# Layer coefficients on GpSimd and ScalarE, list codes ahead of the node search, in a four-layer graph network

### What is the reference?

```python
def _L0_gnn_ref(x, edge_index, W1r, W1i, b1r, b1i, t1r, t1i, ...):
    order = jnp.lexsort((nbr, nodes))          # nodes = [src, dst], nbr = [dst, src]
    nbrs = nbr[order].reshape(N, deg)
    h = x.astype(jnp.complex64)
    h = _layer(h, nbrs, W1r, W1i, b1r, b1i, t1r, t1i, eb1r, eb1i)
    h = _layer(h, nbrs, W2r, W2i, b2r, b2i, t2r, t2i, eb2r, eb2i)
    return h.real

def _layer(h, nbrs, Wr, Wi, br, bi, tr, ti, ebr, ebi):
    h = _crelu(h @ W.T + b)
    w = _evolution_row(deg, tr, ti)            # sin, cos, exp, sqrt of the scalars t
    out = w[0] * h
    for k in range(deg):
        out = out + w[1 + k] * h[nbrs[:, k]]
    return out + (ebr + 1j * ebi)

x = _layernorm(x + _L0_gnn_ref(...)); x = _layernorm(x + _L1_gnn_ref(...))
x = _layernorm(x + _L2_gnn_ref(...)); x = _layernorm(x + _L3_gnn_ref(...))
```

### What does the change do?

The scalar arithmetic of the coefficients moves from VectorE's program to GpSimd's, each step waiting for the one before; two fused operations become two steps each. The 14 scaled identity matrices are made by ScalarE, behind the first layer's products, and TensorE waits for all 14 ahead of the sort's first turn. On SyncE the load of the neighbour chunks is issued ahead of the load of `node_last`. On VectorE the comparison of neighbouring nodes and the codes come ahead of the search, which uses T1 in place of T4; the rest of the restarts comes behind it.

```diff
@@ sync
+            sp.wait_ge(neighbours_stored, 16)
+            sp.dma_start(chunk_nbr[0:MP, :]...).then_inc(chunks_loaded, 16)
             sp.wait_ge(nodes_stored, 16)
             sp.dma_start(node_last[1:P, :], ...).then_inc(last_loaded, 16)
-            sp.wait_ge(neighbours_stored, 16)
-            sp.dma_start(chunk_nbr[0:MP, :]...).then_inc(chunks_loaded, 16)
@@ gpsimd
+            def pool_do(ins):
+                pool_steps[0] += 1
+                ins.then_inc(pool_step, 1)
+                pool.wait_ge(pool_step, pool_steps[0])
+            pool.wait_ge(loaded["t"], 64)
+            pool_do(pool.tensor_scalar(s_(ARG), tv[:, 0:2], root, None, ALU.mult))
...
+            pool.tensor_copy(s_(TMP), s_(B_)).then_inc(args_ready, 1)
+            pool.wait_ge(funcs_ready, 3)
...
+            pool.tensor_scalar(s_(MAG + 2), s_(EX4), -0.5 / root, 0.5 / root, ALU.mult, ALU.add).then_inc(args_ready, 1)
+            pool.wait_ge(funcs_ready, 4)
+            pool_do(pool.tensor_tensor(s_(W0R), s_(SIN + 2), s_(CH), ALU.mult))
...
+            pool.nop().then_inc(coefs_known, 1)
@@ tensor
-            pe.wait_ge(coef_ready, 1)
+            pe.wait_ge(coef_ready, 14)
@@ scalar, behind the first layer's products
+            act.wait_ge(coefs_known, 1)
+            for l in range(2):
+                for c, w in enumerate((W1R, W1I, TMP + 2, W1R, W0R, W0I, TMP)):
+                    act.activation(coef[l][:, c, :], ident[:, :], ACT.Copy, scale=sc[:, w + l:w + l + 1]).then_inc(coef_ready, 1)
@@ vector
-            dve.wait_ge(loaded["t"], 64)
-            step(dve.tensor_scalar(s_(ARG), tv[:, 0:2], root, None, ALU.mult))
...
             dve.wait_ge(loaded["edges"], 32)
             make_keys()
...
-            dve.wait_ge(funcs_ready, 3)
...
-                    step(dve.tensor_scalar(coef[l][:, c, :], ident[:, :], sc[:, w + l:w + l + 1], None, ALU.mult))
-            dve.memset(above[:, :], 0).then_inc(coef_ready, 1)
+            step(dve.memset(above[:, :], 0))
@@ vector, behind the sort
-            row_tests = T4[:, :].rearrange("p (t f) -> p t f", f=P)
+            row_tests = T1[:, :].rearrange("p (t f) -> p t f", f=P)
-            (search of the first nodes: 4 operations, then looking)
-            dve.wait_ge(last_loaded, 16)
             dve.tensor_tensor(keep_f[:, 1:SF], node_f[:, 1:SF], node_f[:, 0:SF - 1], ALU.is_equal)
-            dve.tensor_tensor(keep_f[:, 0:1], node_f[:, 0:1], node_last[:, :], ALU.is_equal)
-            dve.tensor_scalar(restart_f, keep_f, -NEG, NEG, ALU.mult, ALU.add).then_inc(list_ready, 1)
             dve.wait_ge(chunks_loaded, 16)
             (codes: 6 operations, codes_ready)
+            (search of the first nodes: 4 operations, then looking)
+            dve.wait_ge(last_loaded, 16)
+            dve.tensor_tensor(keep_f[:, 0:1], node_f[:, 0:1], node_last[:, :], ALU.is_equal)
+            dve.tensor_scalar(restart_f, keep_f, -NEG, NEG, ALU.mult, ALU.add).then_inc(list_ready, 1)
             dve.wait_ge(neighbours_stored, 16)
             dve.wait_ge(nodes_stored, 16)
             dve.wait_ge(starts_stored, 32)
```

More of the change, by code:

```diff
@@ L352, in gnn_kernel @@
         dve_step = sem("dve_step")
+        pool_step, coefs_known = sem("pool_step"), sem("coefs_known")
         keys_sorted, keys_turned, uppers_held = sem("keys_sorted"), sem("keys_turned"), sem("uppers_held")
@@ L458, in _ @@
             sp.dma_start(first_dram, firsts[:, :]).then_inc(firsts_stored, 16)
+            sp.wait_ge(neighbours_stored, 16)
+            sp.dma_start(chunk_nbr[0:MP, :].rearrange("p (t e) -> p t e", t=MT),
+                         m_dram[0:CHUNKS0 * CE].rearrange("(t p e) -> p t e", p=MP, e=CE)).then_inc(chunks_loaded, 16)
             sp.wait_ge(nodes_stored, 16)
@@ L461, in _ @@
                          allow_slow_non_contiguous=True).then_inc(last_loaded, 16)
-            sp.wait_ge(neighbours_stored, 16)
-            sp.dma_start(chunk_nbr[0:MP, :].rearrange("p (t e) -> p t e", t=MT),
-                         m_dram[0:CHUNKS0 * CE].rearrange("(t p e) -> p t e", p=MP, e=CE)).then_inc(chunks_loaded, 16)
             sp.wait_ge(list_ready, 3)
@@ L606, in _, with s_ @@
             pool.tensor_copy(iota_bf[:, :], iota_f[:, :]).then_inc(consts_ready, 1)
+            pool_steps = [0]
+            def pool_do(ins):
+                pool_steps[0] += 1
+                ins.then_inc(pool_step, 1)
+                pool.wait_ge(pool_step, pool_steps[0])
+            def s_(c, n=2):
+                return sc[:, c:c + n]
+            root = float(LEAVES) ** 0.5
+            pool.wait_ge(loaded["t"], 64)
+            pool_do(pool.tensor_scalar(s_(ARG), tv[:, 0:2], root, None, ALU.mult))
@@ new lines, in _ @@
+            pool_do(pool.tensor_scalar(s_(ARG + 2), s_(ARG), PI / 2, None, ALU.add))
+            pool_do(pool.tensor_scalar(s_(B_), tv[:, 2:4], root, None, ALU.mult))
+            pool_do(pool.tensor_scalar(s_(TMP, 4), s_(ARG, 4), 1.0 / (2 * PI), None, ALU.mult))
+            pool_do(pool.tensor_copy(sci[:, :], s_(TMP, 4)))
+            pool_do(pool.tensor_copy(s_(TMP, 4), sci[:, :]))
+            pool_do(pool.tensor_scalar(s_(MAG, 4), s_(TMP, 4), TWO_PI_HI, None, ALU.mult))
+            pool_do(pool.tensor_tensor(s_(ARG, 4), s_(ARG, 4), s_(MAG, 4), ALU.subtract))
@@ new lines, in _ @@
+            pool_do(pool.tensor_scalar(s_(MAG, 4), s_(TMP, 4), TWO_PI_LO, None, ALU.mult))
+            pool_do(pool.tensor_tensor(s_(ARG, 4), s_(ARG, 4), s_(MAG, 4), ALU.subtract))
+            pool_do(pool.tensor_scalar(s_(TMP, 4), s_(ARG, 4), PI, -2 * PI, ALU.is_gt, ALU.mult))
+            pool_do(pool.tensor_tensor(s_(ARG, 4), s_(ARG, 4), s_(TMP, 4), ALU.add))
+            pool_do(pool.tensor_scalar(s_(TMP, 4), s_(ARG, 4), -PI, 2 * PI, ALU.is_lt, ALU.mult))
+            pool_do(pool.tensor_tensor(s_(ARG, 4), s_(ARG, 4), s_(TMP, 4), ALU.add))
@@ new lines, in _ @@
+            pool_do(pool.tensor_scalar(s_(ARG, 4), s_(ARG, 4), 3.1415925, -3.1415925, ALU.min, ALU.max))
+            pool_do(pool.tensor_scalar(s_(POSB), s_(B_), 0.0, None, ALU.is_gt))
+            pool_do(pool.tensor_scalar(s_(NEGB), s_(B_), 0.0, None, ALU.is_lt))
+            pool_do(pool.tensor_tensor(s_(SGN), s_(POSB), s_(NEGB), ALU.subtract))
+            pool_do(pool.tensor_tensor(s_(ABSB), s_(SGN), s_(B_), ALU.mult))
+            pool.tensor_copy(s_(TMP), s_(B_)).then_inc(args_ready, 1)
@@ new lines, in _ @@
+            pool.wait_ge(funcs_ready, 3)
+            pool_do(pool.tensor_scalar(s_(CH), s_(EX2), 0.5, 0.5, ALU.mult, ALU.add))
+            pool_do(pool.tensor_scalar(s_(SH), s_(EX2), -0.5, 0.5, ALU.mult, ALU.add))
+            pool_do(pool.tensor_tensor(s_(SH), s_(SH), s_(SGN), ALU.mult))
+            pool_do(pool.tensor_scalar(s_(MAG), s_(EX4), -0.5, 0.5, ALU.mult, ALU.add))
+            pool.tensor_scalar(s_(MAG + 2), s_(EX4), -0.5 / root, 0.5 / root, ALU.mult, ALU.add).then_inc(args_ready, 1)
@@ new lines, in _ @@
+            pool.wait_ge(funcs_ready, 4)
+            pool_do(pool.tensor_tensor(s_(W0R), s_(SIN + 2), s_(CH), ALU.mult))
+            pool_do(pool.tensor_tensor(s_(W0R), s_(W0R), s_(MAG), ALU.add))
+            pool_do(pool.tensor_tensor(s_(W0I), s_(SIN), s_(SH), ALU.mult))
+            pool_do(pool.tensor_scalar(s_(W0I), s_(W0I), -1.0, None, ALU.mult))
+            pool_do(pool.tensor_tensor(s_(W1R), s_(SIN + 2), s_(SH), ALU.mult))
+            pool_do(pool.tensor_tensor(s_(TMP), s_(MAG + 2), s_(NEGB), ALU.mult))
@@ new lines, in _ @@
+            pool_do(pool.tensor_scalar(s_(W1R), s_(W1R), 1.0 / root, None, ALU.mult))
+            pool_do(pool.tensor_tensor(s_(W1R), s_(W1R), s_(TMP), ALU.add))
+            pool_do(pool.tensor_tensor(s_(W1I), s_(SIN), s_(CH), ALU.mult))
+            pool_do(pool.tensor_tensor(s_(TMP), s_(MAG + 2), s_(POSB), ALU.mult))
+            pool_do(pool.tensor_scalar(s_(W1I), s_(W1I), -1.0 / root, None, ALU.mult))
+            pool_do(pool.tensor_tensor(s_(W1I), s_(W1I), s_(TMP), ALU.subtract))
+            pool_do(pool.tensor_scalar(s_(TMP), s_(W0I), -1.0, None, ALU.mult))
@@ L609, in _ @@
+            pool_do(pool.tensor_scalar(s_(TMP + 2), s_(W1I), -1.0, None, ALU.mult))
+            pool.nop().then_inc(coefs_known, 1)
             pool.wait_ge(firsts_stored, 16)
@@ L1371, in step @@
                 dve.wait_ge(dve_step, steps[0])
-            def s_(c, n=2):
-                return sc[:, c:c + n]
-            root = float(LEAVES) ** 0.5
-            dve.wait_ge(loaded["t"], 64)
-            step(dve.tensor_scalar(s_(ARG), tv[:, 0:2], root, None, ALU.mult))
[L1380 to L1397, removed]
             dve.wait_ge(loaded["edges"], 32)
@@ L1640, in _ @@
             dve.tensor_scalar(first_cols[:, :], ones[:, :], node_f[:, 0:1], None, ALU.mult).then_inc(firsts_ready, 1)
-            row_tests = T4[:, :].rearrange("p (t f) -> p t f", f=P)
+            row_tests = T1[:, :].rearrange("p (t f) -> p t f", f=P)
             def nodes_of(width):
```

(13 more changed lines are left out.)

### What did one profiled run look like?

One profiled execution on the slowest core, in us unless ns is written; L12 is line 12 of the kernel. 1 busy time (PEld: TensorE's weight loads), 2 busy tenths in 40 slices (PEclk: granted clock), 3 DMA queues, 4 the chain that ended last, 5 costly groups with the idle time before them and its releaser, 6 DMA issues.

```text
span 3012.7 us, 43859 instructions
## 1 busy us (share of the span) xinstructions
PE 1973.6 (66%) x15969; PEld 1452.5 (48%) x15969; DVE 2323.8 (77%) x4243; ACT 701.8 (23%) x1392; POOL 1235.6 (41%) x1034
## 2 busy tenths in 40 slices
PE   3664999998979663333333333333368499989992
PEld 2543555555546442332323322222346398889882
DVE  7888655214999848888888888888643999999994
ACT  2212344101037310111111111111113244434440
POOL 0002000230004017777777777777763000007993
PEclk8885999997989855555555555555568699999996
DMA  2001211141311014555555555455530000000001
GB/s 47 0 1 44 79 78 77 50 177 65 154 39 45 8 43 136 155 149 155 148 148 151 150 149 155 143 150 146 148 95 6 1 2 2 2 2 24 2 2 43
DMA packets 156714, 238.73 MB, mean 79 GB/s; under 512 B 68034, under 2 KB 85076, under 8 KB 154125
## 3 DMA queue, kind: packets, MB, share of 16 engines
q10 hardware_dynamic: 58176, 105.93, 10.9%
q0 software_dynamic: 32576, 59.60, 8.3%
q1 hardware_dynamic: 65805, 71.03, 7.0%
HBM read 152.80 MB, written 83.65 MB: 78 GB/s over the span
## 4 chain that ended last, share of the span: by engine, by line
PE 36%; POOL 29%; DVE 17%; issue 12%; DMA 4%; ACT 1%; POOLq 0%; SPq 0%; ACTq 0%; DVEq 0%
POOL shared L629 21%; POOL T L657 8%; PE bank L814 7%; PE bank L1076 5%; PE bank L1069 4%; PE bank L938 4%; PE bank L817 3%; DVE sort_memory L1527 3%; DVE sort_memory L1528 2%; PE bank L790 2%; DMA shared<-table,idx 2%; PE bank L713 2%; PE bank L715 1%; DMA idx<-m_dram 1%; PE bank L1052 1%
## 5 line engine op out<-in xcount | busy, mean ns | idle before, releaser
L629 POOL DMA_INDIRECT shared<-table,idx x808 | 814.0, 1007 | 407.9 <-issue 236.8
L897 PE MATMUL bank<-ident,shared 128*128 128x128 f32 x808 | 225.2, 434 | 666.6 <-DMA shared<-table,idx 666.6
L657 POOL DMA_INDIRECT T<-row_scan,last_row x50 | 259.8, 5196 | 727.8 <-DMA row_scan<-T 713.2
L897 PEld LDWEIGHTS bank<-ident,shared 128*128 128x128 f32 x808 | 144.5, 217 | 747.2 <-DMA shared<-table,idx 743.4
L1803 DVE TENSOR_TENSOR_SCAN shared<-shared,bank 128x512 f32<-128x512 f32 x202 | 258.5, 1280 | 171.1 <-PE bank L897 106.0
L1076 PE MATMUL bank<-shared,R 128*128 128x216 f32 (+1 forms) x1500 | 344.3, 360 | 0.0
L1256 ACT ACTIVATE shared<-bank 128x512 f32<-128x512 f32 x202 | 120.7, 597 | 944.8 <-PE bank L905 943.2
L2023 DVE TENSOR_TENSOR R<-R,doubled_memory 99x1368 bf16<-99x1368 bf16 x350 | 300.5, 859 | 0.0
L1069 PE MATMUL bank<-R 99*128 99x75 bf16 x6300 | 279.7, 200 | 24.8 <-issue 14.4
L1069 PEld LDWEIGHTS bank<-R 99*128 99x128 bf16 x6300 | 256.2, 99 | 73.8 <-issue 47.7
L1352 ACT ACTIVATE shared<-bank 128x450 f32<-128x450 f32 x350 | 195.9, 563 | 297.7 <-PE bank L1069 296.2
(11 more groups left out here) (370 smaller groups left out, 3132.8 us busy)
## 6 DMA issues: line engine op xcount, KB each, us to landing
shared<-restart_max ACTq DMA_DIRECT2D x202, 256.0 KB, 3.7
scan<-shared ACTq DMA_DIRECT2D x202, 256.0 KB, 3.3
shared<-count_dram SPq DMA_DIRECT2D x10, 2812.5 KB, 9.8
count_dram<-shared SPq DMA_DIRECT2D x7, 2812.5 KB, 8.5
shared<-table,idx POOLq DMA_INDIRECT x808, 3.4
idx<-m_dram SPq DMA_DIRECT2D x202, 2.0 KB
T<-keep_rows SPq DMA_DIRECT2D x2, 1575.0 KB, 6.9
row_scan<-T SPq DMA_DIRECT2D x12, 256.0 KB, 3.5
```

The source lines that it names most:

```text
L629: pool.indirect_dma_start(rows[:, s, j, :], None, table_dram, bass.IndirectOffsetOnAxis(ap=idx[s][:, j:j + 1], axis=0))\
L657: pool.indirect_dma_start(whole_rows[:, t, :], None, row_scan, bass.IndirectOffsetOnAxis(ap=last_row[:, t:t + 1], axis=0))\
L897: mm = pe.transpose(bank[s][:, j:512:4], rows[:, s, j, :], ident[:, :])
```

### What were the times without the change?

| | |
|---|---|
| median of 3 runs | 3013.02 us (3009.45 to 3013.31) |
| profiled execution | 3014.52 us, its span 3012.7 us |
| VectorE busy | 2323.8 us (77% of the span) |
| TensorE busy | 1973.6 us (66%) |
| GpSimd busy | 1235.6 us (41%) |
| ScalarE busy | 701.8 us (23%) |
| last three products of the first layer copied by ScalarE (L1121) | from 41.98 us, 1.21 us |
| first turn of the sort's keys on TensorE (L743) | at 66.68 us |
| neighbour list's store to DRAM (L454) | issued at 262.23 us, landed 2.6 us later |
| restarts made by VectorE (L1660) | from 273.51 us, 0.69 us |
| codes made by VectorE (L1664 to L1670) | from 274.12 us to 277.53 us |

### What was predicted before the run?

VectorE was taken as the limit, sorting alone with all later stages starting from its list. From 3013.0 us, 16.5 came off for the earlier sort and 2.7 was added for the list: 2999.2 us, range 2992 to 3006.

### Did it help?

The edit hardly moved the run time (-0.45%).

The changed kernel takes 2997.72 us (median of 8 runs, 2991.27 to 3005.78) against 3012.65 us for the kernel before in the same comparison. The ratio is 0.9955 with a 95% interval of 0.994 to 0.997, which is 9 to 18 us less.

The account below looks back on a forecast made before the run.

Parts of the forecast that it names:

- The size of the start: Ahead of the sort on VectorE: edges land near 8 us, the sort starts near 12.9, 16.5 us earlier.
- The 4.8 us of keys and signs: VectorE between the edges' landing and the sort: keys, signs and clearing the table take about 4.8 us.
- What the list's order gives back: Between sort and first one-hot: ScalarE and the stores still wait for later restarts, one-hots at 285.5 instead of 282.80, losing 2.7 us.
- the coefficients ready by 47.5 us: ScalarE ends the first layer at 43.2, adds 14 copies; TensorE is free by 47.5, ahead of first transposes about 50.
- GpSimd's steps as 0.3 us each: GpSimd's forty small coefficient steps take about 0.3 us each and fit ahead of ScalarE's copies.
- the way to no gain that the forecast named: GpSimd's dependent steps take 1.3 us each, square root 25 us later, kernel 3017.5 us; chance of slower 0.03.

### Why was the prediction right in its total, and which of its terms were off?

The forecast was 2999 us in a range of 2992 to 3006; the kernel took 2997.72. Moments below are from the start of each profiled execution.

| kernel | sort starts | sort ends | from there to first one-hot | first one-hot | ratio of time to before |
|---|---|---|---|---|---|
| before | 29.4 | 260.1 | 22.7 | 282.8 | 1 |
| the change | 16.2 | 245.6 | 24.5 | 270.1 | 0.9955 (0.994 to 0.997) |
| coefficients moved, list as before | 16.1 | 245.6 | 22.8 | 268.45 | 0.996 (0.9946 to 0.9974) |
| list's order alone | 29.2 | 259.5 | 24.5 | 284.0 | 1.0014 (1.0004 to 1.0023) |
| the change, restarts ahead of the search | 16.1 | 246.2 | 20.1 | 266.3 | 0.996 (0.9947 to 0.9973) |
| the change, 14 clearings ahead of the sort | 32.8 | 263.3 | 24.2 | 287.5 | 1.0015 (1.0006 to 1.0025) |

**The main cause.** The gain is the sort's earlier start. Before, VectorE made the coefficients' arguments, scalars and 14 scaled matrices ahead of the sort, and began by waiting for four scalars that land at 12.7 us. With that work on GpSimd and ScalarE the sort starts 13.2 us earlier. The change of the coefficients alone took the ratio to 0.996. With the sort held back by work that computes nothing, until 3.4 us behind its old start, the ratio was 1.0015. The kernel's time follows the first one-hot as far as its spread lets one see: from the first one-hot to the end the six profiled executions took from 2722.0 to 2729.9 us, the kernel before the longest.

**The size of the start was wrong.** The forecast let the edge lists land near 8 us, worked out from bytes moved per slice, and so the sort start near 12.9 us, a gain of 16.5 us. The lists land at 11.2 us and the sort starts at 16.2: the term is 13.2 us. The 4.8 us of keys and signs between the two was right (11.21 to 16.17 is 4.96). The likely reason, which no run isolates: the bytes of a slice don't tell whose they are, and the node features' transfer, issued at 3.72 us, ran beside the edge lists.

**What the list's order gives back was right in kind, and 1 us too large.** The forecast saw that ScalarE still waits for the restarts ahead of the turned codes, and the one-hots for the restarts' stores, and put the loss at 2.7 us; it is 1.75 (24.49 less 22.74). Most of the difference lies in the restarts: the forecast had them made 20.7 us behind the sort's end, and they were made 19.9 us behind it. With the order alone changed the kernel was slower, by 1 to 7 us. With the restarts moved ahead of the search the stretch fell to 20.1 us, which shows that the wait for them is the loss, and that codes ahead of the search need not be one.

**Two smaller parts.** The forecast had the coefficients ready by 47.5 us, ahead of a first turn near 50; they were ready at 46.4 and the turn came at 53.5. It took GpSimd's steps as 0.3 us each. For the most part beside the sort, the 20 steps ahead of ScalarE's sine took 8.4 us, 0.42 us from one to the next, and the five ahead of its square root 2.75 us, 0.55 from one to the next; so the root came 3.8 us later than before (25.77 against 21.99). With VectorE clearing a buffer in place of sorting it came at 22.01. The slack held the delay: before, ScalarE stood idle for 4.3 us up to 32.4 until its bias vectors were loaded, and after the change for 0.6 us, up to 32.2. The last 14 steps ended at 33.90, and the last coefficient was 7.1 us early. So the way to no gain that the forecast named, steps of 1.3 us on GpSimd, did not come about.

**What the sum left out, and where luck helped.** The start gave 3.3 us less than forecast, the list's order lost 0.95 us less, and the sort, whose length the forecast left as it was, took 1.2 us less. No run isolates why; in the six profiled executions it took between 229.4 and 230.7 us. Together the first one-hot came 12.7 us earlier, where the forecast has 13.8. From 3013.0 us that makes 3000.3, still in the range. That the median came within 2 us of the forecast is in part luck: the errors of the two terms had opposite signs, and the time moved by a little more than the first one-hot, 15 us in medians (the interval of 9 to 18 us holds 12.7 too) and 14.6 between the two profiled executions. Of the latter, 2.6 us arose between 590 and 747 us, in a stretch that the change does not touch; in the other stretches behind the first one-hot the differences went both ways and nearly cancelled. Windows of that stretch, columns: length, busy time of PE, PEld, DVE, ACT, POOL, granted clock, DMA share, GB/s. Kernel before:

```profile
604.00:763.00 159.00, 151.29 (x687) 86.48 (x686) 51.26 (x147) 11.90 (x24) 28.57 (x30) 0.86 0.32 114
```

Kernel after:

```profile
590.60:747.00 156.40, 148.89 (x689) 84.95 (x688) 51.26 (x147) 11.88 (x24) 28.56 (x30) 0.87 0.32 116
```

The kernel with the list's order alone changed, slower than before, has the short stretch too:

```profile
604.30:761.00 156.70, 149.20 (x691) 85.08 (x690) 51.39 (x148) 11.90 (x24) 28.58 (x30) 0.87 0.31 116
```

and the whole change with the sort held back has the long one:

```profile
608.20:767.20 159.00, 151.48 (x687) 86.62 (x686) 51.27 (x147) 11.91 (x24) 28.57 (x30) 0.85 0.31 114
```

The granted clock is here a mean over its two levels of 1.2 and 2.4 GHz. In the first 100 us of the stretch TensorE was busy throughout, at 1.00, in both kernels. Then it paused, for 7.7 us in all before and 7.5 after, and the clock fell: the rest took 59.00 us at 0.63 before and 56.40 us at 0.64 after. The 50 products with `wt_all` in it take 469, 443, 443 and 471 ns on average in the four executions above. With the coefficients alone moved the stretch took 156.9 us, with the restarts ahead of the search 159.0. So a short stretch goes with neither half of the change; it is a spread from execution to execution, for which the products' means point to the clock, and it is of the size of what the list's order loses. That is why the 1.7 to 3.8 us which the traces show at the first one-hot can't be told apart in the times.

### What carries over to other kernels?

When an engine works alone at the start, ask what its first wait is for and what it computes ahead of its long stage: moving scalar work off it was worth the whole shift here, 13.2 us, because the other engines had slack until the first point where it was needed. An operation that is moved later takes everything that waits on its semaphore with it, so look for the waits that the reordering left unchanged. Differences of two or three microseconds in three thousand are read from the trace at the stage, since the times spread by more.

### What did the runs show of the hardware?

GpSimd's small steps slowed down beside VectorE's sort. Timeline of GpSimd in the kernel after, one step ahead of the sort's first operation at 16.17 us and some beside it, with two operations of the sort on VectorE:

```profile
14.77 0.23 POOL L629 TENSOR_SCALAR sc<-sc 128x4 f32<-128x4 f32 x1
...
26.06 0.22 POOL L652 TENSOR_TENSOR sc<-sc 128x2 f32<-128x2 f32 x1 [0.32 <-ACT sc L1197]
...
26.26 0.63 DVE L1544 TENSOR_TENSOR sort_memory<-sort_memory 128x448 f32<-128x448 f32 x1
26.35 0.58 POOL L653 TENSOR_TENSOR sc<-sc 128x2 f32<-128x2 f32 x1
...
26.80 0.62 DVE L1545 TENSOR_TENSOR sort_memory<-sort_memory 128x448 f32<-128x448 f32 x1
...
27.01 0.46 POOL L654 TENSOR_TENSOR sc<-sc 128x2 f32<-128x2 f32 x1
...
33.45 0.45 POOL L665 TENSOR_SCALAR sc<-sc 128x2 f32<-128x2 f32 x1
```

The last 14 steps, from L652 to L665, with VectorE clearing a buffer in place of sorting, in the kernel with the sort held back:

```profile
22.29 0.20 POOL L652 TENSOR_TENSOR sc<-sc 128x2 f32<-128x2 f32 x1 [0.32 <-ACT sc L1197]
...
22.57 0.20 POOL L653 TENSOR_TENSOR sc<-sc 128x2 f32<-128x2 f32 x1
...
22.84 0.19 POOL L654 TENSOR_TENSOR sc<-sc 128x2 f32<-128x2 f32 x1
...
26.02 0.22 POOL L665 TENSOR_SCALAR sc<-sc 128x2 f32<-128x2 f32 x1
```

These 14 steps took 7.84 us beside the sort (26.06 to 33.90) and 3.95 us beside the clearings (22.29 to 26.24). Beside the sort each of them ended within 0.1 us behind the VectorE operation that was running when it began: the step from 26.35 ended at 26.93, VectorE's operation at 26.89; the step from 27.01 ended at 27.47, VectorE's at 27.42. VectorE lost nothing: the first operation of each pair over 128x448 took 626 ns on average up to the first turn before, and 625 ns after. The Trainium skill, "SBUF — State Buffer", section "Who interferes with whom", says that a VectorE instruction with two inputs in SBUF contends with a GpSimd instruction that reads SBUF, and that one with at most one input there, outside the two-port modes, does not. The trace agrees: the sort's operations in the lines above have two inputs in SBUF, the clearings none. The sort's operations with one tensor input held a step too (VectorE's from 29.84 to 30.23, a step from 29.98 to 30.29); no run shows whether these use a two-port mode.
